# Wide score products, fewer expert products and a shorter Gram-Schmidt end in a one-core transformer chain

### Which lines change?

- `pick_experts` makes ten products with a full weight of 128 columns and all 32 one-hot columns; `place_experts` on DVE (four calls of five copies, in four successive Gram-Schmidt steps) sorts the result; ACT's copy goes.
- Keys are masked instead of queries, into a strided tile `km` with a sequence's four masked copies side by side. `scores` makes 64 products for a half: a sequence's 32 columns of q for one row group stand, 128 columns of `km` move. The four row groups come in turn, and all four banks end together.
- The exponentials, now with queries on the partitions, are turned by PE (`ex_turn`, four 128x128 turns for a bank, into the scores' own bank) and copied by ACT (banks 0, 2) and DVE (banks 1, 3); `turn` goes.
- Gram-Schmidt: `gse` by one SCALAR_TENSOR_TENSOR; the last update, `gs_diag` and the last root go, the norms come from the roots of the 32 steps, and the transpose moves ahead of the norming.
- All fillers but the first eight go.
- The lists are in a new order. PE now:

```diff
...
+EX_EVAC = ("exT_act", "exT_dve", "exT_act", "exT_dve")
...
-                for o in range(A):
-                    for c in range(Q):
-                        mm(picked[c * A:(c + 1) * A, o * 8:(o + 1) * 8],
-                           expw[:, o * A:(o + 1) * A], view(onehot, c * Q, [(HB, NT), (1, Q)],
-                                                            rows=EX), start=True, stop=True)
-                for c in range(Q):
-                    for k in range(2):
-                        i = mm(picked[c * A:(c + 1) * A, A * 8:A * 8 + 8],
-                               expbe[:, k * P:k * P + A],
-                               view(onehot, c * Q, [(HB, NT), (1, Q)], rows=EX),
-                               start=(k == 0), stop=(k == 1))
+                for o8 in range(A // Q):
+                    mm(picked[:, B * o8:B * o8 + B], expw[:, o8 * P:(o8 + 1) * P], onehot[:],
+                       start=True, stop=True)
+                for k in range(2):
+                    i = mm(picked[:, A * 8:A * 8 + B], expbe[:, k * P:(k + 1) * P], onehot[:],
+                           start=(k == 0), stop=(k == 1))
...
-            def scores(t, pair):
+            def scores(t):
 
                 pe.wait_ge(ld["bf"], 16)
-                for r in pair:
+                for r in range(Q):
                     pe.wait_ge(s[("hF_ready", "q_ready", "k_ready", "v_ready")[r]], t + 1)
                     mm(bank[t][SCORE_BANK[r]][:], identb[:], view(maskr, 0, [(0, HB), (1, S)]),
                        start=True, stop=False, skip_group_check=True)
-                pe.wait_ge(s["k_ready"], t + 1)
-                for h in (0, 2, 1, 3):
-                    pe.wait_ge(s["qm_dve" if h < 2 else "qm_act"], 2 * t + h % 2 + 1)
-                    for b in range(HB):
-                        sl = slice(b * S, (b + 1) * S)
-                        for r in pair:
-                            rows_ = slice(r * A, (r + 1) * A)
-                            i = mm(bank[t][SCORE_BANK[r]][h * S:(h + 1) * S, sl],
-                                   qm[t][rows_, h * HT + b * S:h * HT + (b + 1) * S],
-                                   k32[t][rows_, sl], start=False, stop=(b == HB - 1),
-                                   skip_group_check=True)
-                            if h == Q - 1 and b == HB - 1:
-                                i.then_inc(s[f"s_ready{t}"], 1)
+                pe.wait_ge(s["km_dve"], t + 1)
+                pe.wait_ge(s["km_act"], t + 1)
+                for b in range(HB):
+                    c, j = divmod(b, Q)
+                    for r in range(Q):
+                        rows_ = slice(r * A, (r + 1) * A)
+                        i = mm(bank[t][SCORE_BANK[r]][j * S:(j + 1) * S, c * P:(c + 1) * P],
+                               q32[t][rows_, b * S:(b + 1) * S], km[t][rows_, b * P:(b + 1) * P],
+                               start=False, stop=(b == HB - 1), skip_group_check=True)
+                        if b == HB - 1:
+                            i.then_inc(s[f"s_ready{t}"], 1)
...
+            def ex_turn(t, r):
+
+                pe.wait_ge(ld["eye"], 16)
+                pe.wait_ge(s[f"ex_ready{t}"], r + 1)
+                for c in range(Q):
+                    i = nc.tensor.transpose(bank[t][SCORE_BANK[r]][:, c * P:(c + 1) * P],
+                                            ex[t][:, r * HT + c * P:r * HT + (c + 1) * P],
+                                            ident[:])
+                i.then_inc(s[f"exT_pre{t}"], 1)
...
-                pe.wait_ge(s[f"exT_ready{t}"], r + 1)
+                pe.wait_ge(s[f"{EX_EVAC[r]}{t}"], EX_EVAC[:r + 1].count(EX_EVAC[r]))
                 if r == 0:
-                    pe.wait_ge(s[f"ex_ready{t}"], 2)
+                    pe.wait_ge(s[f"{EX_EVAC[1]}{t}"], EX_EVAC[:2].count(EX_EVAC[1]))
...
-                    i = mm(fin[half, 0:P], gwT[half, :], uvT[half, :], start=True, stop=True)
+                    i = mm(fin[half, 0:P], gwn[half, :], uvT[half, :], start=True, stop=True)
...
-            def evac_experts():
-                act.wait_ge(s["pick_pre"], 1)
-                nc.scalar.copy(expT[:], picked[:, 0:A * 8 + 8]).then_inc(s["expT_ready"], 1)
...
-            def mask_q(t):
-
-                act.wait_ge(s["q_ready"], t + 1)
+            def mask_k(t):
+
+                act.wait_ge(s["k_ready"], t + 1)
                 for h in (2, 3):
-                    nc.scalar.activation(qm[t][:, h * HT:(h + 1) * HT], q32[t][:], ACT.Copy,
-                                         scale=headmask[:, h:h + 1]).then_inc(s["qm_act"], 1)
+                    i = nc.scalar.activation(view(km[t], h * S, [(P, HB), (1, S)]),
+                                             view(k32[t], 0, [(S, HB), (1, S)]), ACT.Copy,
+                                             scale=headmask[:, h:h + 1])
+                i.then_inc(s["km_act"], 1)
...
+            def evac_ex(t, r):
+                act.wait_ge(s[f"exT_pre{t}"], r + 1)
+                nc.scalar.copy(exT[t][:, r * HT:(r + 1) * HT], bank[t][SCORE_BANK[r]][:])\
+                    .then_inc(s[f"exT_act{t}"], 1)
...
-                v.tensor_scalar(gse[:, 2 * i:2 * i + 2], view(gw, i, [(GW - i, 2)], rows=2 * R),
-                                gsr[:, c], gsr[:, c], ALU.mult, ALU.mult)\
+                v.scalar_tensor_tensor(gse[:, 2 * i:2 * i + 2],
+                                       view(gw, i, [(GW - i, 2)], rows=2 * R), gsr[:, c],
+                                       view(gsr, i, [(0, 2)], rows=2 * R), ALU.mult, ALU.mult)\
                     .then_inc(s["gs_e"], 1)
...
-            def gs_diag():
-
-                dve.wait_ge(s["gs_g"], R)
-                v.tensor_tensor_reduce(gsjunk[:], gw[:, 0:R], gsdiag[:], 1.0, 0.0, ALU.mult,
-                                       ALU.add, gsd[:]).then_inc(s["gs_fin"], 1)
+            def gs_turn():
+
+                dve.wait_ge(s["gs_w"], R)
+                v.transpose(gwT[:], gw[:, R:2 * R]).then_inc(s["gs_fin"], 1)
 
             def gs_unit():
 
+                dve.wait_ge(s["gs_n"], R)
+                v.tensor_scalar(gsl[:], gsn[:], GS_EPS, None, ALU.add).then_inc(s["gs_fin"], 1)
                 dve.wait_ge(s["gs_fin"], 2)
-                v.tensor_scalar(gsne[:, R:R + 1], gsn[:, R:R + 1], 0.0, GS_EPS, ALU.max, ALU.add)\
-                    .then_inc(s["gs_fin"], 1)
+                v.reciprocal(gsu[:], gsl[:]).then_inc(s["gs_fin"], 1)
                 dve.wait_ge(s["gs_fin"], 3)
-                v.reciprocal(gsr[:, R:R + 1], gsne[:, R:R + 1]).then_inc(s["gs_fin"], 1)
-                dve.wait_ge(s["gs_fin"], 4)
-                dve.wait_ge(s["gs_w"], R)
-                v.tensor_scalar(gwn[:], gw[:, R:2 * R], gsr[:, R:R + 1], None, ALU.mult)\
-                    .then_inc(s["gs_fin"], 1)
-                dve.wait_ge(s["gs_fin"], 5)
-                v.transpose(gwT[:], gwn[:]).then_inc(s["gs_fin"], 1)
+                v.tensor_tensor(gwn[:], gwT[:], gsu[:], ALU.mult).then_inc(s["gs_fin"], 1)
...
+            def place_experts(c):
+
+                dve.wait_ge(s["pick_pre"], 1)
+                for o4 in range(Q):
+                    v.tensor_copy(view(expT, o4 * 8, [(Q * 8, A // Q), (Q, NT), (1, Q)], c * A, A),
+                                  view(picked, c * Q, [(B, A // Q), (HB, NT), (1, Q)], o4 * A, A))
+                v.tensor_copy(view(expT, A * 8, [(Q, NT), (1, Q)], c * A, A),
+                              view(picked, A * 8 + c * Q, [(HB, NT), (1, Q)], c * A, A))\
+                    .then_inc(s["expT_ready"], 1)
...
-            def turn(t, r):
-
-                sl = slice(r * HT, (r + 1) * HT)
-                dve.wait_ge(s[f"ex_ready{t}"], r + 1)
-                v.transpose(exT[t][:, sl], ex[t][:, sl]).then_inc(s[f"exT_ready{t}"], 1)
+            def evac_ex(t, r):
+
+                dve.wait_ge(s[f"exT_pre{t}"], r + 1)
+                v.tensor_copy(exT[t][:, r * HT:(r + 1) * HT], bank[t][SCORE_BANK[r]][:])\
+                    .then_inc(s[f"exT_dve{t}"], 1)
...
```

More of the change, by code:

```diff
@@ L125, in build @@
         k32 = [sb(f"k32{t}", HT) for t in range(NT)]
-        qm = [sb(f"qm{t}", Q * HT) for t in range(NT)]
+        km = [sb(f"km{t}", Q * HT) for t in range(NT)]
         vbd = [sb(f"vbd{t}", HB * Q * HD) for t in range(NT)]
@@ L574, in _ @@
             pre(0, 'tsr')
+            pick_biases()
+            pre(1, 'sr0')
+            pre(0, 'nr')
+            pre(1, 'nr')
+            pick_experts()
             pre(0, 'sr1')
@@ L577, in _ @@
             z(0)
-            pick_experts()
-            pre(1, 'tsr')
-            pick_biases()
-            pre(0, 'nr')
-            pre(1, 'nr')
             y0_x(0)
             y0_branch(0, 'nr')
+            y0_x(1)
             y0_branch(0, 'tsr')
             y0_branch(0, 'sr')
-            pre(1, 'sr0')
-            y0_x(1)
+            z(1)
+            pre(1, 'tsr')
+            y0_branch(1, 'nr')
             y0_branch(1, 'tsr')
-            z(1)
+            y0_branch(1, 'sr')
             aT(0)
```

(45 more changed lines are left out.)

201 lines of the change are left out of this document (90 added, 111 removed).

### Where does the old version spend its time?

How to read it: one execution, slowest core, us unless ns; L and a number is a source line. 1 busy time by engine, 2 the same in 40 slices (tenths; PEclk the granted TensorE clock), 3 DMA queues, 4 the chain that set the end, 5 groups by cost and what they waited for, 6 DMA issues and landing times.

```text
span 138.9 us, 5318 instructions
## 1 busy us (share of the span) xinstructions
PE 123.9 (89%) x2270; PEld 83.6 (60%) x2275; DVE 79.0 (57%) x391; ACT 49.7 (36%) x88; POOL 49.2 (35%) x95
## 2 busy tenths in 40 slices
PE   6998599999986974999999759998999999999990
PEld 2335432977534432979945657955746775678790
DVE  0653336375999699933159535057986748463233
ACT  0551111118160459004078900006139755322100
POOL 8633325433448867662022220001242632410000
PEclk9999755799999999655559955559999999999559
DMA  4994000000000000000000000000000000000004
GB/s 139 291 301 168 5 0 0 2 0 5 0 0 5 0 2 7 5 5 7 5 0 5 5 5 5 0 5 5 5 2 5 0 0 0 0 0 0 5 0 153
DMA packets 2403, 3.97 MB, mean 29 GB/s; under 512 B 555, under 2 KB 1323, under 8 KB 2379
## 3 DMA queue, kind: packets, MB, share of 16 engines
q1 hardware_dynamic: 1776, 3.29, 7.4%
q10 hardware_dynamic: 603, 0.33, 0.8%
HBM read 3.10 MB, written 0.52 MB: 26 GB/s over the span
## 4 chain that ended last, share of the span: by engine, by line
PE 74%; DVE 17%; issue 5%; ACT 2%; POOL 1%; DVEq 0%; ACTq 0%
PE P L443 17%; PE P L294 8%; PE P L498 5%; PE P L492 5%; PE P L338 4%; PE P L250 3%; PE P L348 3%; PE P L538 2%; DVE st L1114 2%; PE P L521 2%; PE P L273 2%; DVE exT L1185 2%; DVE gse L1053 2%; PE P L434 2%; PE P L403 2%
## 5 line engine op out<-in xcount | busy, mean ns | idle before, releaser
L872 POOL TENSOR_TENSOR gsn<-gw,half_pos 64x1 f32<-64x1 f32 x32 | 17.4, 545 | 57.2 <-DVE gw L1044 56.9
L443 PE MATMUL P<-k,qm 32*32 32x32 f32 x1024 | 24.4, 228 | 4.1 <-issue 2.3
L443 PEld LDWEIGHTS P<-k,qm 32*32 32x32 f32 x1024 | 23.7, 142 | 6.9 <-issue 6.9
L250 PE MATMUL P<-filler 128*128 128x512 bf16 x46 | 13.4, 423 | 2.0 <-DVE filler L1232 1.2
L1177 DVE TENSOR_REDUCE mx<-P 128x16 bf16<-128x512 f32 x8 | 5.2, 686 | 16.0 <-PE P L443 16.0
L1051 DVE RECIPROCAL gsr<-gsne 64x1 f32<-64x1 f32 x32 | 4.7, 148 | 14.0 <-POOL gsne L872 14.0
L1053 DVE TENSOR_SCALAR gse<-gw,gsr 64x2 f32<-64x2 f32 x32 | 11.3, 353 | 1.2
L294 PE MATMUL P<-xF,w 128*128 128x512 f32 x16 | 11.7, 833 | 0.0
L872 POOL TENSOR_TENSOR rstd<-ve,half_neg 128x4 f32<-128x4 f32 x8 | 8.3, 1043 | 4.7 <-DVE ve L1121 4.5
L765 ACT ACTIVATE ex<-P 128x512 f32<-128x512 f32 x8 | 4.4, 596 | 14.9 <-PE P L453 14.9
L250 PEld LDWEIGHTS P<-filler 128*128 128x128 bf16 x51 | 4.8, 105 | 7.0 <-issue 2.8
(11 more groups left out here) (154 smaller groups left out, 212.2 us busy)
## 6 DMA issues: line engine op xcount, KB each, us to landing
w<-in_w SPq DMA_DIRECT2D x1, 512.0 KB, 7.0
rows<-in_rows SPq DMA_DIRECT2D x1, 384.0 KB, 6.2
w<-in_w0b SPq DMA_DIRECT2D x1, 320.0 KB, 5.2
w<-in_w SPq DMA_DIRECT2D x1, 288.0 KB, 5.7
xF<-in_xFa SPq DMA_DIRECT2D x1, 256.0 KB, 2.8
xF<-in_xFb SPq DMA_DIRECT2D x1, 256.0 KB, 4.6
w<-in_w SPq DMA_DIRECT2D x1, 256.0 KB, 6.4
out_dram<-res SPq DMA_DIRECT2D x1, 256.0 KB, 2.1
```

Of the source, the lines that this page charges most:

```text
L250: mm(dst[:], filler[:, 0:P], filler[:], start=first, stop=first, skip_group_check=True)
L443: i = mm(bank[t][SCORE_BANK[r]][h * S:(h + 1) * S, sl], qm[t][rows_, h * HT + b * S:h * HT + (b + 1) * S], k32[t][rows_, sl], start=False, ...
L872: return nc.gpsimd.tensor_tensor(out, a, b, op)
```

### How fast was the old version?

| | us |
|---|---|
| median of 3 runs (141.89 to 143.29) | 142.71 |
| the profiled execution | 140.81 |
| its span, first to last instruction | 138.9 |
| PE busy | 123.9 (89%) |
| DVE busy | 79.0 (57%) |
| ACT busy | 49.7 (36%) |
| POOL busy | 49.2 (35%) |
| mean granted TensorE clock | 0.826 |

### What did the forecast say?

PE was taken to bound the kernel (74% of the chain). Eight stages summed to a 121.0 us span against 138.9; 1.9 to the execution and 1.9 to the median gave 124.8, said as 125, range 117 to 133.

### Faster or slower?

The edit saved 16.8% of the run time.

The changed kernel takes 117.75 us (median of 4 runs) against 142.3 for the kernel before on the same chip; the ratio is 0.832, interval 0.819 to 0.846. The profiled run took 118.14, span 116.3.

A forecast was written before the change was run, and what follows sets the result against it.

The forecast's parts named there:

- C and E: Score products of half 0 and of half 1: 13.4 to 6.5 us and 14.9 to 6.5 us, at the lower clock.
- The first rival: Clock stays at 1.00 in the scores: 3.3 us a half, 6.4 us off the sum, 118.4 us; chance 0.15.
- the 64 x 0.448: One half's 64 score products if nothing overlapped at the lower clock: 28.7 us.
- A: The experts, from the start until half 0's first sum is complete: 28.4 to 21.1 us.
- the third rival: The clock falls at the experts as before: 4.5 us more, 129 us; chance 0.10.
- B: From half 0's complete first sum to the first score product: 27.2 to 27.7 us.
- D and F: Between the halves' scores, 7.7 to 13.8 us; from half 1's scores to its x1, 14.8 to 13.7 us.
- G: Feed-forward part until the Gram-Schmidt vectors are multiplied: 17.4 to 17.7 us, Gram-Schmidt ending within 1 us of PE.
- H: The tail, from the multiplied Gram-Schmidt vectors to the end: 15.1 to 14.0 us, clock kept at 0.76.
- Fillers at nothing: Removing PE's fillers, nearly all inside waits, was worth nothing directly; their cover is the clock.

The follow-up runs named there:

- the two width experiments: Changed kernel with each 128-column score product cut into four of 32 columns (146.76 us, ratio 1.024) or two of 64 (126.23 us, ratio 0.890).
- both controls: The changed kernel run again, unchanged, twice, as the measure for experiments beside it: 122.75 us and 120.01 us.
- the first control: The changed kernel again, unchanged, beside the three Gram-Schmidt and POOL experiments: 122.75 us (118.0 to 125.26), ratio 0.837.
- the second control: The changed kernel once more, unchanged, beside the version that fills PE's wait for the Gram-Schmidt vectors: 120.01 us (116.95 to 120.7).

### Why was the prediction right, and where it was not?

Right: faster by far, from the experts and the scores, with fillers that had been worth little. In detail:

- **C and E, 13.0 forecast, 3.85 measured.** Two choices failed. The larger is "2048 columns for each row group as before, so one half costs what one pair cost". Passes are priced by number: at the upper clock 14.8 ns for 128 columns, 13.6 for 64, and 16.4 to 20 for 32 (the two width experiments and the earlier trace rows). 128 passes at the 16.4 ns of the earlier trace rows are 2.1 us. The row was there; I divided its time by columns where it had to be divided by passes. The 2.2 "at once" that I read from it need not be an overlap of row groups: the 32-column cut, with all four row groups and four strips in use, pays no less for a pass. The smaller is "I take the lower clock from there to the end of each half's scores": the clock did fall, from 38 to 48, but was back at 1.00 from 50 on, before the first score, and half 0's scores ran at 1.00 in the profiled runs of both controls too. The run with 24 fillers shows what the lower clock costs: 2.82 for 1.90. So of the 4.6 us a half by which the forecast was too long, 0.9 is the clock and 3.7 the price of a pass.
 The first rival had the clock right and the price wrong (3.3 a half, measured 1.90 and 1.98). That its 118.4 is near the measured time is in part luck: the 2.7 that its scores were too long, with the 2.3 between profiled runs and medians, pay for the 4.5 that the other stages took more.
 The Trainium skill, page "TensorE: Matmul & The Clock Gate", section "Measured speedup vs the span model", has a line for sixteen tiles, 10.6 times, beside the one for four that the prediction took, both for products of 512 columns; the new order does use sixteen. By it the 64 x 0.448 would be an estimate of 2.7 us at the lower clock and half of that at the upper. The 2.82 at the lower clock is near the first, and the 1.90 lies above the second.
- **A, 21.1 forecast, 22.95.** The clock fell behind the experts (0.50 from 16 to 18), the third rival in part. In the run with the old Gram-Schmidt end it held, and the first sum ended at 21.13: the term was right, its condition a matter of the run. DVE's placements were hidden.
- **B, 27.7 forecast, 29.99.** PE idles 8.5 of the 30 us. ACT was to be the late engine ahead of the scores; it was DVE, held up by POOL (1.14 for 0.16). In the middle PE waited 2.47 us for DVE's up-bias copy of half 1; the kernel before had a wait of 0.66 and 1.46 of fillers at this place. Of the 2.3 that B took more, 0.86 are POOL's by the run with its subtraction moved; the rest was not traced.
- **D and F, 27.5 forecast, 25.2.** In this run at 1.00 all through; I had half 1's products of D and the first of F at the lower level. It is not so in every run: in both controls the clock fell behind half 0's scores, to 0.53 from 58.8 to 64 and to between 0.54 and 0.60 from 58 to 62.
- **G, 17.7 forecast, 18.93.** "It ends within 1 us of PE in both": it ended 1.7 after. The new scale form costs 0.21 in place of 0.28 or 0.29, and a step 2.02 in place of 2.08, not 1.94, since I had the new form at 0.15. The shortened end took 1.60 from the last row; without it G would be 1.8 longer.
- **H, 14.0 forecast, 15.40.** The clock was 0.59, not 0.76.
- **Fillers at nothing.** Held for the changed kernel: with 24 put back the total did not fall (121.86 against 117.75). What their removal costs the kernel before lies between nothing and 3 us.

The new order of the lists was not run by itself, so what it gives is in the stages' sums and nowhere apart.

### What carries over to other kernels?

Divide the time of a row of small matmuls by passes as well as by columns before pricing a change of shape: if passes of two widths show about the same ns, as 64 and 128 columns do here, the count is paid and not the width. Before moving work into an engine's idle time, look at what stands behind it in that engine's order; and where a chain ends last, fill the wait with work that does not need it.

### What did the runs show of the hardware?

PE stops for up to 2.7 us at fixed places of its instruction list, in some runs and not in others. PE in the first control:

```profile
...
48.28 0.48 PE L421 MATMUL P<-w,hF 128*32 128x32 f32 x18 [1.84 <-issue]
...
58.24 0.50 PE L439 MATMUL P<-km,q 32*32 32x128 f32 x28 [2.06 <-issue]
...
```

Between the two gaps lie 18 + 2 + 2 + 4 + 100 = 126 passes (the last of the values, queries, keys, masks, scores), each a weight load and a product; in the kernel with 64-column products 187 score passes, 2.73 us, follow the gap in its values after 191 other passes, 378 in all, three times 126. The page of that kernel has 12 packets on the instruction queue where the changed kernel's has 10, with 512 more of PE's instructions; the one with 32 columns has 16, with 1,536 more; before had 18. So about 256 instructions come with a packet. In the first control 33 GB/s flow from 45.5 to 46.0 us and from 55.5 to 56.0, some 16 KB each, a tenth of what this queue brings, and PE stops at 46.4 and at 56.2. That PE is there before its next instructions fits all this, and was not shown. The changed kernel's profiled run shows no such gap; before's shows 2.12, 0.83 and 1.43, so part of what fewer passes gave may be this. It is one reason why the runs of one kernel spread: the two stops are 3.9 of the 7.1 us by which that run is longer than the changed kernel's profiled one. The clock is another: the second control has no such stop and is 1.9 us longer, with the clock at 0.54 to 0.60 from 58 to 62 us. The Trainium skill, page "Runtime: NRT & Kernel Launch", section "Instruction fetch mechanics", has blocks of 256 instructions and calls the cost of a boundary mostly hidden; the place agrees, the cost here does not behind runs of 14 ns passes.

The clock fell within the passes of 32 columns (from 1.00 to 0.50 in the 32-column run) and stayed at 1.00 within those of 64 and of 128 in the runs that began them at 1.00. And a small operation on DVE stood still while POOL streamed 512 columns: 1.14 us for a shift that takes 0.16 once POOL's subtraction has moved.
